# Weight parts moved from GpSimd to VectorE, late query blocks and fewer fillers in a fused perceiver block

## Chip, cores and metric

The kernel runs on the eight cores of one Trainium2 chip. Each core computes 33 query tokens of one of two batch elements; nothing is exchanged between the cores. The metric is the device time in microseconds of the slowest core, the median of several runs.

## What is computed

Three residual layers follow one another on x (2 x 128 x 512), each on a layer norm of its input. D is 512, there are 16 heads of 32, and the context has 2048 rows.

```
q = LN(x) @ Wq + bq ; k = ctx @ Wk + bk ; v = ctx @ Wv + bv      (per head of 32)
x = x + softmax(q k^T / sqrt(32)) v @ Wo + bo
Q,K,V = LN(x) @ W_Q^T, W_K^T, W_V^T                               (per token, 16 x 32)
x = x + softmax(Q) @ (softmax(K^T) @ V)                           (within a token)
n = LN(x) ; n' = n shifted by one token
r = sigmoid((mu_r n + (1-mu_r) n') @ W_r^T) ; k = relu((mu_k n + (1-mu_k) n') @ W_k^T)^2
x = x + r * (k @ W_v^T)
```

## The kernel before

All data are float32. Where more precision is wanted than one pass of TensorE gives, an operand is split: ScalarE copies it to the reduced type (the high part), and the low part is the difference. The weights w_q, w_k, f_r and f_v of the second and third layer are split into three bf16 parts: ScalarE writes part 0, someone subtracts it from the weight in place (the *rest*), ScalarE copies the rest as part 1, and someone subtracts again and writes part 2 (the *last*). The parts of w_q and f_r are made by VectorE in two halves of 1024 columns (`weight_rest` L818, `weight_last` L824); those of w_k and f_v by GpSimd in four pieces of 512 columns (L1245 and L1255 for w_k, L1259 and L1264 for f_v).

**Prologue.** TensorE runs warm-up products (L288), the mean and variance of x (L298), then the queries: for each of four blocks m of 128 features, the weights `wq_sb` times the centred x `cen0` (L494), eight passes a block in the trace (two for each float32 product). VectorE multiplies the result by 1/std (L923) and adds the bias for each of the four heads in the block (L926), writing the block-diagonal `q_blk`. `absorbed(h)` multiplies the key weights by `q_blk` for two blocks (L344): keys are never made, the logits are ctx times this product `qp`. ScalarE and VectorE split `qp` into high and low part (L660, L844) and each context tile `ct` likewise (L650, L850). The order on TensorE is three query blocks, `absorbed(0)`, the fourth block, then the 16 key tiles of the first half of the heads (`logits`: three groups of four passes, L368, L372, L376), with `absorbed(1)` and the key bias (L354) behind tile 1. SP's queue brings x, the four query blocks, the first half of the key weights, and the context in five loads, the first two of two tiles each.

**Middle.** The second half's logits follow, then the weighted sums of both halves (L406, L407, L412), during which the weights of the later layers are loaded and split. Behind weighted tile 5 of the second half come the softmax sums and the first half's head outputs (L448), behind tile 10 half of the output projection (`output_half`, L485), behind tile 12 the mean of the half-done residual (L298), which waits for VectorE's L1025. `weighted_last` ends the last two tiles dt by dt (L462 to L464), and between them projects the second half's values (L448); for each dt VectorE must have scaled the sums into `u_sb` (L1037). On VectorE the order is written out by hand, and everything ahead of L1037 in that order delays it: f_r's rests, the residual L1025, the mean L1028, the centring L1029 and f_r's last parts. Then come the heads' outputs (L752, L1041), the mean of y (L479) and the rest of the output projection.

**Tail.** The second and third layer are chains of short steps. TensorE runs `stay_busy` products (L294) where it would wait: among others four ahead of L593 and seven ahead of the `f_k` projection (L308). The latter waits for `mix_k`, which the first `shares` on VectorE sets (L1162). The third layer then needs f_r's parts (L320) and f_v's (L332, L320).

Of the kernel before, what the change touches and what calls it, by code (L numbers as in the profile page):

```python
# [30 lines left out]
Q_BANKS = (0, 1, 3, 3)  # L31
# [25 lines left out]
CT_LOADS = ((0, 2), (2, 4), (4, 8), (8, 12), (12, 16))  # L57
# [8 lines left out]
def perceiver(nc, x, cols, consts, bv, wq, wkt, ctx_t, ctx_r, wv, wo, w_q, w_k, w_v, f_k, f_r, f_v, out):  # L66
    with ExitStack() as ctx:
# [6 lines left out]
        def place(name, shape, dt=F32):  # L74
# [73 lines left out]
        at[0] = s_at  # L148
        cen0 = place("cen0", [P, KT, TP])
        sq0 = place("sq0", [P, KT, TQ])  # L150
        xn0 = place("xn0", [P, KT, TQ])
# [57 lines left out]
            "in_x in_cols in_const in_bv eps_set avg_set ones_set pad_set dve_chain act_chain mix_set bk_set "  # L209
# [15 lines left out]
        rest_set = {n: sem("rests_" + n) for n in w_parts}  # L225

# [18 lines left out]

        block = ctx.enter_context(nc.Block())

        @block.sync
        def _(sp):
            sp.dma_start(x_t[:, :, :], x).then_inc(S["in_x"], 16)  # L250
            for m in range(KT):
                sp.dma_start(wq_sb[:, m, :, :], wq[:, m, :, :]).then_inc(in_wq[m], 16)
                if m == 1:
                    sp.dma_start(colt[:, :, :], cols).then_inc(S["in_cols"], 16)

            def key_weights(h):
                sp.dma_start(wkt_sb[:, h * MPH:(h + 1) * MPH, :], wkt[:, h * MPH:(h + 1) * MPH, :]).then_inc(in_wkt[h], 16)

            key_weights(0)
            for i, (a, b) in enumerate(CT_LOADS):  # L260
                sp.dma_start(ct_raw[:, a:b, :, :], ctx_t[:, a:b, :, :]).then_inc(in_ct[i], 16)
                if i == 1:
                    key_weights(1)
            sp.dma_start(const[:, :, :], consts).then_inc(S["in_const"], 16)
            for i, (a, b) in enumerate(CR_LOADS):
                sp.dma_start(cr_raw[:, a:b, :], ctx_r[:, a:b, :]).then_inc(in_cr[i], 16)
# [17 lines left out]
        def _(pe):  # L284
# [50 lines left out]
            def absorbed(h):  # L335
# [4 lines left out]
                for i in range(MPH):  # L340
                    m = h * MPH + i
                    pe.wait_ge(S["q_set"], HPT * (m + 1))
# [15 lines left out]
            def logits(h, t):  # L358
# [3 lines left out]
                if h == 0 and t % 2 == 0:  # L362
                    pe.wait_ge(S["ct_hi_set"], t // 2 + 1)
# [5 lines left out]
                if h == 0 and t % 2 == 0:  # L369
                    pe.wait_ge(S["ct_lo_set"], t // 2 + 1)  # L370
# [119 lines left out]
            def queries(m):  # L490

                pe.wait_ge(in_wq[m], 16)
                for kt in range(KT):
                    last = pe.matmul(ps[:, Q_BANKS[m], m * TP:(m + 1) * TP], wq_sb[:, m, kt, :], cen0[:, kt, :],  # L494
                                     start=kt == 0, stop=kt == KT - 1)
# [57 lines left out]
            pe.wait_ge(rest_set["w_k"], 2 * KT)  # L553
# [4 lines left out]
            pe.wait_ge(rest_set["w_q"], 4)  # L558
# [28 lines left out]
            stay_busy(4, 0)  # L587
# [28 lines left out]
            stay_busy(7, 7)  # L616
# [7 lines left out]
            pe.wait_ge(rest_set["f_r"], 4)  # L624
            pe.wait_ge(S["mix_split"], 1)
            project_parts(3, "f_r", mix_parts).then_inc(S["r_mm"], 1)
            pe.wait_ge(rest_set["f_v"], 2 * KT)
# [5 lines left out]
        def _(act):  # L633
# [14 lines left out]
            def context_t_high(pair):  # L648
                act.wait_ge(in_ct[load_of(2 * pair, CT_LOADS)], 16)
                act.activation(ct_hi[:, 2 * pair:2 * pair + 2, :, :], ct_raw[:, 2 * pair:2 * pair + 2, :, :],  # L650
                               ACT.Copy).then_inc(S["ct_hi_set"], 1)
# [37 lines left out]

            act.wait_ge(S["eps_set"], 1)  # L690
            load_table(ACT.Sqrt)
            deviation(0)
            load_table(ACT.Exp)
            context_t_high(0)
            absorbed_high(0, 0)
            absorbed_high(0, 1)
            for t in range(NKT):
                if t % 2 == 0 and t // 2 + 1 < PAIRS:
                    context_t_high(t // 2 + 1)
                scores(0, t)  # L700
                if t == 1:
# [33 lines left out]
            for name in ("w_q", "w_k"):  # L735
                for half in range(2):
                    weight_part(name, 1, half)
            for name in ("f_r", "f_v"):
                for half in range(2):
# [588 lines left out]
```

## Time and profile before

| | us |
|---|---|
| median of 3 runs (162.3 to 163.75) | 162.67 |
| the profiled execution | 162.81 |
| its span (slowest core) | 161.0 |
| TensorE busy | 149.2 (93%) |
| VectorE busy | 120.4 (75%) |
| ScalarE busy | 81.3 (51%) |
| GpSimd busy | 29.3 (18%) |
| one key tile of logits, 12 passes, in the chain | 1.45 |
| absorbing two blocks (L344 x16), in the chain | 1.80 |
| key bias (L354 x8), in the chain | 0.90 |
| centring L1029, 132 columns | 1.11 |
| another subtraction of 132 columns (L832) | 0.30 |
| ScalarE's first copy of a weight half (L688), two | 1.99 |

The busy times are shares of the slowest core's span. Busy TensorE is not TensorE at its best: it is busy at half clock as well, and the granted clock (1.00 is 2.4 GHz, 0.50 is 1.2 GHz) has to be read beside it. VectorE isn't the busiest engine, but its order decides when some inputs of TensorE are ready.

### The profile page before, as it was taken

The page shows a single profiled execution, that of the slowest core. Times are in us where ns is not written, and L with a number is a line of the kernel's source. Part 1 is how long each engine was busy: PE and PEld are TensorE (multiplying, and loading weights), DVE is VectorE, ACT ScalarE, POOL GpSimd, SP SyncE. Part 2 cuts the span into 40 slices and gives each one's busy share as a digit, 9 for nine tenths or more (in the row PEclk, how much of TensorE's full clock was granted, in tenths as well). Part 3 has the DMA queues.
Part 4 walks back from the last instruction along what each step waited for, and adds up shares of the span by engine and source line. Part 5 has one row for each costly group of instructions (what it writes and reads, how often), then busy time and mean ns, then how long its engine had stood idle before and what let it go on. Part 6 is the DMA issues. An engine that isn't in the chain of part 4 may idle for free.

```text
span 161.0 us, 3111 instructions; the slowest of 8 cores (156.6 to 161.0 us)
## 1 busy us (share of the span) xinstructions
PE 149.2 (93%) x1281; PEld 143.3 (89%) x1281; DVE 120.4 (75%) x220; ACT 81.3 (51%) x138; POOL 29.3 (18%) x41
## 2 busy tenths in 40 slices
PE   7399999998999999999999999999884899989992
PEld 7299999998998999999999999999874799856892
DVE  0335956679699999793999889999895355877484
ACT  3405474676686488712855832850936104555310
POOL 3040000000000000020000094019999600000000
PEclk9957999999999999999999999999998799997799
DMA  4999999991000000049998001507150000000000
GB/s 52 273 248 421 326 313 352 350 342 69 2 2 4 0 0 0 4 155 287 305 297 326 2 4 24 236 0 265 16 244 0 0 2 4 4 0 0 0 4 17
DMA packets 4189, 19.93 MB, mean 124 GB/s; under 512 B 848, under 2 KB 976, under 8 KB 2256
## 3 DMA queue, kind: packets, MB, share of 16 engines
q1 hardware_dynamic: 4176, 19.74, 37.7%
q8 instruction: 10, 0.16, 0.4%
q14 instruction: 3, 0.02, 0.1%
HBM read 19.68 MB, written 0.07 MB: 123 GB/s over the span
## 4 chain that ended last, share of the span: by engine, by line
PE 63%; DVE 23%; ACT 5%; DMA 4%; issue 3%; SPq 0%; DVEq 0%; ACTq 0%
PE ps L372 9%; PE ps L376 8%; PE ps L368 8%; PE ps L412 5%; PE ps L406 5%; PE ps L407 5%; DMA wq_sb<-in_wq 4%; PE ps L494 4%; PE ps L308 3%; DVE f_r_sb L818 3%; DVE f_r_parts L824 3%; PE ps L344 3%; PE ps L294 3%; PE ps L320 2%; DVE rs L904 2%
## 5 line engine op out<-in xcount | busy, mean ns | idle before, releaser
L406 PE MATMUL ps<-p_hi,cr_hi 128*128 128x264 f32 x120 | 31.0, 289 | 0.0
L407 PE MATMUL ps<-p_hi,cr_lo 128*128 128x264 f32 x120 | 30.4, 284 | 0.0
L407 PEld LDWEIGHTS ps<-p_hi,cr_lo 128*128 128x128 f32 x120 | 22.7, 189 | 0.0
L406 PEld LDWEIGHTS ps<-p_hi,cr_hi 128*128 128x128 f32 x120 | 22.6, 188 | 0.0
L372 PE MATMUL ps<-qp_hi,ct_lo 128*128 128x264 f32 x128 | 20.9, 285 | 0.5 <-DVE ct_lo L850 0.5
L368 PE MATMUL ps<-qp_hi,ct_hi 128*128 128x264 f32 x128 | 21.3, 288 | 0.0
L376 PE MATMUL ps<-qp_lo,ct_hi 128*128 128x264 f32 x128 | 20.7, 283 | 0.0
L666 ACT ACTIVATE sc<-ps 128x264 f32<-128x264 f32 x32 | 12.5, 391 | 14.6 <-PE ps L376 13.9
L412 PE MATMUL ps<-p_lo,cr_hi 128*128 128x264 f32 x120 | 19.5, 284 | 0.0
L372 PEld LDWEIGHTS ps<-qp_hi,ct_lo 128*128 128x128 f32 x128 | 17.6, 188 | 0.7 <-DVE ct_lo L850 0.7
L368 PEld LDWEIGHTS ps<-qp_hi,ct_hi 128*128 128x128 f32 x128 | 17.6, 188 | 0.1
L376 PEld LDWEIGHTS ps<-qp_lo,ct_hi 128*128 128x128 f32 x128 | 17.6, 188 | 0.0
L412 PEld LDWEIGHTS ps<-p_lo,cr_hi 128*128 128x128 f32 x120 | 16.6, 188 | 0.0
L679 ACT ACTIVATE p_hi<-sc 128x528 fp32r<-128x528 f32 x16 | 10.2, 640 | 9.7 <-PE ps L412 9.5
L889 DVE TENSOR_TENSOR p_lo<-sc,p_hi 128x528 fp32r<-128x528 f32 x16 | 11.5, 720 | 1.4 <-ACT p_hi L679 1.1
L850 DVE TENSOR_TENSOR ct_lo<-ct_raw,ct_hi 128x1024 fp32r<-128x1024 f32 x8 | 9.8, 1224 | 3.7 <-ACT ct_hi L650 3.7
L866 DVE TENSOR_TENSOR top<-top,sc 128x528 f32<-128x528 f32 x12 | 8.6, 715 | 4.2 <-ACT sc L666 4.1
L672 ACT ACTIVATE sc<-sc 128x528 f32<-128x528 f32 x16 | 10.1, 640 | 2.3 <-DVE sc L885 2.3
L650 ACT ACTIVATE ct_hi<-ct_raw 128x1024 fp32r<-128x1024 f32 x8 | 8.4, 1054 | 5.4 <-DMA ct_raw<-in_ctx_t 5.4
L1236 POOL TENSOR_TENSOR res<-x_t,colt 128x132 f32<-128x132 f32 x1 | 0.6, 619 | 57.7 <-PE ps L376 57.7
L885 DVE TENSOR_TENSOR sc<-sc,shift 128x528 f32<-128x528 f32 x16 | 10.8, 703 | 0.2
L856 DVE TENSOR_TENSOR cr_lo<-cr_raw,cr_hi 128x1024 fp32r<-128x1024 f32 x8 | 9.8, 1222 | 1.0 <-ACT cr_hi L655 0.9
(202 smaller groups left out, 274.9 us busy)
## 6 DMA issues: line engine op xcount, KB each, us to landing
cr_raw<-in_ctx_r SPq DMA_DIRECT2D x4, 1024.0 KB, 23.1
ct_raw<-in_ctx_t SPq DMA_DIRECT2D x3, 1024.0 KB, 15.5
wq_sb<-in_wq SPq DMA_DIRECT2D x4, 256.0 KB, 6.7
wkt_sb<-in_wkt SPq DMA_DIRECT2D x2, 512.0 KB, 9.7
ct_raw<-in_ctx_t SPq DMA_DIRECT2D x2, 512.0 KB, 9.8
w_q_sb<-in_w_q SPq DMA_DIRECT2D x1, 1024.0 KB, 7.3
w_k_sb<-in_w_k SPq DMA_DIRECT2D x1, 1024.0 KB, 10.1
wv_sb<-in_wv SPq DMA_DIRECT2D x1, 1024.0 KB, 13.2
```

The costliest lines, as they stand in the source:

```text
L368: pe.matmul(o, ct_hi[:, t, kt, :], qp_hi[:, kt, c], start=kt == 0, stop=False)
L372: pe.matmul(o, ct_lo[:, t, kt, :], qp_hi[:, kt, c], start=False, stop=False)
L376: last = pe.matmul(o, ct_hi[:, t, kt, :], qp_lo[:, kt, c], start=False, stop=kt == KT - 1)
L406: pe.matmul(o, cr_hi[:, t, d], hi, start=t == 0, stop=False)
L407: pe.matmul(o, cr_lo[:, t, d], hi, start=False, stop=False)
L412: last = pe.matmul(o, cr_hi[:, t, d], lo, start=False, stop=t == NKT - 1)
L666: act.activation(sc[:, h, t, :], ps[:, n % 2, 0:HC], ACT.Copy).then_inc(S["s_set"], 1)
L672: act.activation(src, src, ACT.Exp, scale=SCALE).then_inc(S["p_set"], 1)
L679: act.activation(p_hi[:, g % SLOTS, :, :], sc[:, h, 2 * pair:2 * pair + 2, :], ACT.Copy).then_inc(S["p_hi_set"], 1)
L850: dve.tensor_tensor(ct_lo[:, o, :, :], ct_raw[:, o, :, :], ct_hi[:, o, :, :].bitcast(F32), ALU.subtract).then_inc(S["ct_lo_set"], 1)
L885: dve.tensor_tensor(o, o, tiles_over(shift[:, h, :], 2), ALU.add).then_inc(S["sub_set"], 1)
L889: dve.tensor_tensor(p_lo[:, h, 2 * pair:2 * pair + 2, :], sc[:, h, 2 * pair:2 * pair + 2, :], p_hi[:, (h * PAIRS + pair) % SLOTS, :, :].bi ...
```

## The change

1. **Weights.** GpSimd keeps only the rests of w_k, as `key_rest(0..1)` after w_q's last parts and `key_rest(2..3)` after the value bias. w_k's last parts go to VectorE in two halves, before the residual L1025; f_r's last parts move behind it. f_v's rests and lasts go to VectorE in pieces of 512 columns: rests 0 and 1 before the first L1037, 2 and 3 after the second, last 0 after the third; lasts 1 and 2 after the residual of the first layer, last 3 after the second `shares`. One addition to the running sum is moved ahead of a low part, and the sum over wo ahead of another. ScalarE's copies of the weights are reordered to match. New semaphores `last_set` count the last parts alone.
2. **Prologue.** x is normalised before the queries, so that the bias is added straight from PSUM; VectorE adds it for two heads of a block and ScalarE for the other two. Blocks 2 and 3 are computed behind key tile 3, `absorbed(1)` and the key bias behind tile 5. The first two context tiles come in loads of one tile and are split one by one. SP's order is x, query blocks 0 and 1, first key weights, context tiles 0, 1, 2 to 3, query blocks 2 and 3, tiles 4 to 7, second key weights, the rest. The small column load goes to ScalarE's queue. Each load of query weights, key weights and context reads one contiguous piece of memory. Eight warm-up products are added ahead of the queries and three ahead of `absorbed(0)`.
3. **Fillers.** Four `stay_busy` products become two, seven become four.

In the diff, `pe`, `act`, `dve` and `pool` are TensorE, ScalarE, VectorE and GpSimd; the `weight_part` calls are ScalarE's, the `weight_rest`, `weight_last` and `value_` calls VectorE's, the `key_rest` calls GpSimd's.

```diff
-CT_LOADS = ((0, 2), (2, 4), (4, 8), (8, 12), (12, 16))
+CT_LOADS = ((0, 1), (1, 2), (2, 4), (4, 8), (8, 12), (12, 16))
+CT_PARTS = ((0, 1), (1, 2), (2, 4), (4, 6), (6, 8), (8, 10), (10, 12), (12, 14), (14, 16))
+CT_AT = (0, 1, 2, 4, 6, 8, 10, 12)
+LATE_QUERIES = 3
+LATE_ABSORBED = 5
...
             variances(0, 2)
-            pe.wait_ge(S["cen_set"], 1)
-            for m in range(KT - 1):
+            warm_up(WARM_UPS + 2)
+            pe.wait_ge(S["xn_set"], 1)
+            for m in range(MPH):
                 queries(m)
+            warm_up(WARM_UPS // 2)
             absorbed(0)
-            queries(KT - 1)
             for t in range(NKT):
                 logits(0, t)
-                if t == 1:
+                if t == LATE_QUERIES:
+                    for m in range(MPH, KT):
+                        queries(m)
+                if t == LATE_ABSORBED:
                     absorbed(1)
                     key_bias()
...
-            stay_busy(4, 0)
+            stay_busy(2, 0)
...
-            stay_busy(7, 7)
+            stay_busy(4, 7)
...
+            def query_heads(m):
+                act.wait_ge(S["q_mm"], m + 1)
+                for j in range(HPT // 2, HPT):
+                    o = slice(HD * j, HD * (j + 1))
+                    act.activation(q_blk[o, m, j, :], tokens(Q_BANKS[m])[o, m, :], ACT.Identity,
+                                   bias=colt[o, BQ, m:m + 1]).then_inc(S["q_set_act"], 1)
...
+            for half in range(2):
+                weight_part("w_q", 1, half)
+            for half in range(2):
+                weight_part("f_r", 0, half)
+            weight_part("w_k", 1, 0)
+            for half in range(2):
+                weight_part("f_r", 1, half)
+            weight_part("w_k", 1, 1)
+            for part in range(2):
                 for half in range(2):
-                    weight_part(name, 1, half)
+                    weight_part("f_v", part, half)
...
+            def value_rest(kt):
+                dve.wait_ge(part_set["f_v"], kt * 2 // KT + 1)
+                dve.tensor_tensor(w_sb["f_v"][:, kt, :], w_sb["f_v"][:, kt, :], w_parts["f_v"][:, 0, kt, :],
+                                  ALU.subtract).then_inc(rest_set["f_v"], 1)
...
             for half in range(2):
                 weight_rest("f_r", half)
+            for half in range(2):
+                weight_last("w_k", half)
             dve.wait_ge(S["y_mm"], 1)
             dve.wait_ge(S["res_set"], 1)
             dve.tensor_tensor(res[:, :, :], res[:, :, :], tokens(6), ALU.add).then_inc(S["res_half"], 1)
+            for half in range(2):
+                weight_last("f_r", half)
...
-            dve.wait_ge(S["pv_mm"], PAIRS + 3)
-            for half in range(2):
-                weight_last("f_r", half)
-
+            value_rest(0)
+            value_rest(1)
             for dt in range(KT):
...
+                if dt == 1:
+                    value_rest(2)
+                    value_rest(3)
+                if dt == 2:
+                    value_last(0)
...
             pool.wait_ge(S["wo_sum"], 1)
             pool.tensor_tensor(wo_mean[:, :, :], over(wo_sum[:, :], P), tiles_over(avg[:, :], MPH),
                                ALU.mult).then_inc(S["wo_mean"], 1)
+            pool.wait_ge(last_set["w_q"], 2)
+            key_rest(0)
+            key_rest(1)
             pool.wait_ge(S["a_set"], HPT)
...
+            key_rest(2)
+            key_rest(3)
```

## Rows read from the trace of the kernel before

**Rows 1.** The page's head.

```profile
span 161.0 us, 3111 instructions; the slowest of 8 cores (156.6 to 161.0 us)
```

**Rows 2.** Spans and granted clocks of the cores.

```profile
core 1: 159.5 us, clock 0.975
```

**Rows 3.** Waits of core 5: engine, line, releaser; total, times, longest.

```profile
PE ps L448 <- DVE u_sb L1037: 2.8, 1, 2.8
...
PE ps L494 <- DMA wq_sb<-in_wq: 2.0, 1, 2.0
...
PE ps L298 <- DVE res L1025: 0.5, 1, 0.5
```

**Rows 4.** Timeline of VectorE, 88 to 132: start, duration, line, operation.

```profile
91.32 0.70 DVE L898 TENSOR_TENSOR acc<-acc,sc 128x528 f32<-128x528 f32 x1
...
94.01 3.26 DVE L898 TENSOR_TENSOR acc<-acc,sc 128x528 f32<-128x528 f32 x2
...
99.13 1.21 DVE L818 TENSOR_TENSOR w_q_sb<-w_q_sb,w_q_parts 128x1024 f32<-128x1024 f32 x1
...
110.73 1.03 DVE L1019 TENSOR_TENSOR acc<-acc,rs 128x264 f32<-128x264 f32 x1
111.69 4.28 DVE L818 TENSOR_TENSOR f_r_sb<-f_r_sb,f_r_parts 128x1024 f32<-128x1024 f32 x2
...
118.30 4.17 DVE L824 TENSOR_TENSOR f_r_parts<-f_r_sb,f_r_parts 128x1024 bf16<-128x1024 f32 x2
```

**Rows 5.** Timeline of GpSimd, same stretch: first and last of four groups.

```profile
92.36 5.94 POOL L1245 TENSOR_TENSOR w_k_sb<-w_k_sb,w_k_parts 128x512 f32<-128x512 f32 x4 [22.96 <-PE ps L412]
...
121.36 5.49 POOL L1264 TENSOR_TENSOR f_v_parts<-f_v_sb,f_v_parts 128x512 bf16<-128x512 f32 x4
```

**Rows 6.** Timeline of TensorE, core 5, 99 to 131.

```profile
122.87 0.84 PE L448 MATMUL ps<-u_sb,wv_sb 128*128 128x132 f32 x4 [2.78 <-DVE u_sb L1037]
...
128.78 0.66 PE L479 MATMUL ps<-a_t,wo_mean 128*128 128x96 f32 x4 [0.61 <-issue]
```

**Rows 7.** The same stretch of core 4.

```profile
121.59 0.72 PE L448 MATMUL ps<-u_sb,wv_sb 128*128 128x132 f32 x4 [2.78 <-DVE u_sb L1037]
...
125.94 0.66 PE L479 MATMUL ps<-a_t,wo_mean 128*128 128x96 f32 x4 [0.61 <-issue]
```

**Rows 8.** Windows of core 5: busy time by engine, granted clock, DMA share, GB/s.

```profile
8.00:10.00 2.00, 2.00 (x10) 2.00 (x11) 0.05 (x1) 0.03 (x1) 1.17 (x2) 0.50 0.90 240
...
124.00:126.00 2.00, 2.00 (x11) 2.00 (x11) 0.43 (x1) 0.00 (x0) 2.00 (x3) 0.50 0.00 0
```

**Rows 9.** Timeline of TensorE, core 5, 0 to 24.

```profile
7.82 5.41 PE L494 MATMUL ps<-cen,wq_sb 128*128 128x96 f32 x24 [2.00 <-DMA wq_sb<-in_wq]
13.02 2.52 PE L344 MATMUL ps<-q_blk,wkt_sb 128*128 128x132 f32 x16
...
16.19 0.73 PE L368 MATMUL ps<-qp_hi,ct_hi 128*128 128x264 f32 x4
...
21.80 0.75 PE L368 MATMUL ps<-qp_hi,ct_hi 128*128 128x264 f32 x4
```

**Rows 10.** The same stretch of core 1.

```profile
5.84 1.92 PE L494 MATMUL ps<-cen,wq_sb 128*128 128x96 f32 x16
```

**Rows 11.** Timeline of VectorE, core 5, 0 to 16.

```profile
11.79 1.03 DVE L926 TENSOR_SCALAR q_blk<-xn,colt 32x33 f32<-32x33 f32 x4
```

**Rows 12.** Timeline of ScalarE, core 5, 0 to 16.

```profile
13.42 1.06 ACT L650 ACTIVATE ct_hi<-ct_raw 128x1024 fp32r<-128x1024 f32 x1 [5.39 <-DMA ct_raw<-in_ctx_t]
```

**Rows 13.** Timeline of core 5, 131 to 161: fillers and what follows them.

```profile
142.82 1.04 PE L294 MATMUL ps<-w_q_parts 128*128 128x512 bf16 x4
...
147.15 3.13 PE L294 MATMUL ps<-w_q_parts 128*128 128x512 bf16 x7
...
148.15 0.43 DVE L1162 TENSOR_TENSOR xmix<-cen_parts,mix 128x264 f32<-128x264 f32 x1
```

**Rows 14.** The same stretch of TensorE in core 0.

```profile
145.93 1.68 PE L294 MATMUL ps<-w_q_parts 128*128 128x512 bf16 x7
```

More of the change, by code:

```diff
@@ L30 @@
 WARM_UPS = 6
-Q_BANKS = (0, 1, 3, 3)
+Q_BANKS = (0, 1, 2, 3)
 NKT = LK // P
@@ L693, in _ @@
             load_table(ACT.Exp)
+            act.wait_ge(S["in_cols"], 16)
+            act.wait_ge(S["zero_set"], 2)
+            for m in range(MPH):
+                query_heads(m)
             context_t_high(0)
@@ L697, in _ @@
             for t in range(NKT):
-                if t % 2 == 0 and t // 2 + 1 < PAIRS:
-                    context_t_high(t // 2 + 1)
+                if t in CT_AT:
+                    context_t_high(CT_AT.index(t) + 1)
                 scores(0, t)
-                if t == 1:
+                if t == LATE_QUERIES:
+                    for m in range(MPH, KT):
+                        query_heads(m)
+                if t == LATE_ABSORBED:
                     absorbed_high(1, 0)
@@ L734, in _ @@
                 high_parts(1, pair)
-            for name in ("w_q", "w_k"):
-                for half in range(2):
-                    weight_part(name, 1, half)
-            for name in ("f_r", "f_v"):
-                for half in range(2):
-                    weight_part(name, 0, half)
-            for name in ("f_r", "f_v"):
-                if name == "f_v":
-                    act.wait_ge(S["pv_mm"], PAIRS + 5)
-                for half in range(2):
-                    weight_part(name, 1, half)
+            for half in range(2):
[7 more added lines that the diff above has]
+            for part in range(2):
+                for half in range(2):
+                    weight_part("f_v", part, half)
             load_table(ACT.Sqrt)
@@ L932, in _ @@
             absorbed_low(0, 1)
[L933 to L934 removed]
             for t in range(NKT):
[L936 to L938 removed]
+                if t in CT_AT:
+                    context_t_low(CT_AT.index(t) + 1)
+                if t == LATE_QUERIES:
+                    for m in range(MPH, KT):
+                        query_columns(m)
+                if t == LATE_ABSORBED:
                     absorbed_low(1, 0)
@@ L1025, in _ @@
             dve.tensor_tensor(res[:, :, :], res[:, :, :], tokens(6), ALU.add).then_inc(S["res_half"], 1)
+            for half in range(2):
+                weight_last("f_r", half)
             dve.wait_ge(S["res_half"], 1)
@@ L1319 @@
     out = nc.dram_tensor("out", [P, KT, TQ], F32, kind="ExternalOutput").ap()
-    perceiver(nc, out=out, **args)
+    ctx_t = [args.pop(f"ctx_t{i}") for i in range(len(CT_LOADS))]
+    ctx_r = [args.pop(f"ctx_r{i}") for i in range(len(CR_LOADS))]
+    perceiver(nc, ctx_t=ctx_t, ctx_r=ctx_r, out=out, **args)
     r = run_bass_kernel_spmd(nc, maps, core_ids=list(range(CORES)))
```

135 lines of the change are left out of this document (68 added, 67 removed).

## The prediction

> **What bounds the kernel now.** All times are of core 5, the slowest, unless said. Its span is 161.0 us, the fastest core's 156.6 [rows 1]. The table of cores comes first, because the kernel is timed by its slowest core: core 1, which the sum needs too, takes 159.5 [rows 2]. Then the waits: the page shows TensorE busy almost everywhere, so a gain must shorten its work, speed its clock or fill one of its few waits. Three matter: 2.8 us before the projection of the second half (L448) for VectorE's scaled sums (L1037), 0.5 us for the residual (L1025), 2.0 us for the first query weights [rows 3].
>
> VectorE's timeline tells why L1037 is late. An addition of 528 columns takes 0.70 us, but two take 3.26; the subtraction of a weight half of 1024 columns takes 1.21 (1.14 from start to start), but the same form later takes 2.14, and the last parts of f_r 2.08 each [rows 4]. The slow ones lie under GpSimd's subtractions of weights, four groups of four, the first 5.94 us long, the last 5.49 [rows 5]; the fast ones lie where GpSimd is idle. The late L1037 also costs clock: from the first L448 to L479 core 5 needs 5.9 us [rows 6], core 4 4.35 for the same work [rows 7], and in core 5 the granted clock then stands at 0.50, the level of 1.2 GHz [rows 8]. So 1.55 us more are lost there.
>
> **Prologue.** Core 5 starts its queries at 7.82, makes 24 passes in 5.41 us, and starts the first logits at 16.19 and those of the third key tile at 21.80 [rows 9]. The clock stands at 0.50 in the queries [rows 8]; at full clock 16 such passes take 1.92, 0.12 each [rows 10].
> After the change only two query blocks stand ahead. Taken from the same start 7.8 (same weights, same place in the queue; the added normalisation of one VectorE operation and the eight warm-ups lie inside the 2.0 us of waiting): 16 passes 1.9 at full clock, the heads 2 x 0.26 on each of two engines instead of 4 x 0.26 [rows 11], 0.5; the 16 absorbing passes, about 0.12 each, 1.9; ScalarE's copy of the first half of them, overlapping them by half, 0.4. Logits start at 12.5. Both operands must be there: the two-tile context load lands at 13.42 today, with 2.1 MB at and ahead of it [rows 12]. In the new order 1.1 MB bring the key weights and 1.35 MB one context tile; in proportion that is 7.0 and 8.6. The other bound is no earlier landing at all: the key weights are there by 13.02 today [rows 9]. I take 9.5 and 10.5, since the first transfers have a fixed part; neither binds. At 13.0 they would cost 2.7 us.
> From 12.5 to the end of the sixth tile: six tiles at 1.45 (four in 5.8), 8.7; 0.5 for the staggered parts of the first; 0.7 because tiles 2 and 3 are split after tile 0's scores are copied and the low part follows 1.1 us of ScalarE and 1.2 of VectorE; two late query blocks 1.9; absorbing 1.8; key bias 0.9: 27.0. Today the third tile starts at 21.8 to 22.0 [rows 9] and the sixth ends 5.8 later, 27.8. Gain 0.8 to 0.9, far less than the 3.7 us by which logits start earlier, since the late query blocks are moved and not removed. Loads sit past one another in SP's queue: context tiles 4 to 7 come behind the late query weights (3.6 MB), the second key weights behind them (4.1 MB); their users come at 20 and 23 us. In proportion to today's first 13 us, 4.1 MB would take until 26, but today the load rate rises after the first transfers and no later tile is waited for, so I book nothing and keep 1.5 us as the bound. The column load goes to ScalarE's queue ahead of its first table load, with 4 us idle behind it: nothing. Core 1 starts its queries at 5.84 [rows 10] and gains nothing here.
>
> **Weights.** In today's time, at L1037: taken away is GpSimd's load under VectorE. Two additions 3.26 to 1.4 and the fold with them, 2.7 in all; f_r's rests 4.28 to 2.3, its last parts 4.17 to 2.3 [rows 4]; centring and one low part, 1.0 together: 7.6 us. Added ahead of L1037: the last parts of w_k, 2 x 1.14, half of f_v's rests, 2 x 0.6, and one wait of about 1.0 for ScalarE's second w_k copy, which now stands behind f_r's: 4.5. An addition moved into a gap gives 0.7. L1037 starts at 122.4 - 7.6 + 4.5 - 0.7 = 118.6, and TensorE needs it from 119.6 (the 2.8 us end at 122.87 [rows 6], less 0.5 for the residual, now ready at 114.1). So the 2.8 go, with 0.5 us to spare once L1037's own 0.4 is counted. Behind the first L1037 come three pieces of f_v ahead of the heads' outputs and three after them, 0.6 each. The first three are hidden by TensorE's groups of 0.7 to 1.2 between the L1037s, the next two by w_k's projection (1.9), for which VectorE waits, the last by f_k's; I cost them at nothing, and without cover at 0.6 each. ScalarE's copies of f_v now end just as its table load must start; a late one would cost up to 1. Two GpSimd subtractions still meet the scaling at L1019, 1.03 today [rows 4], and perhaps one f_r rest. For the second I take one uncontended; contended it is 1.0 later, which uses the slack up and costs 0.5.
> The Trainium skill (SBUF — State Buffer, Who interferes with whom) calls the port pair shared by VectorE and GpSimd an exclusive lock. By that rule each meeting could cost a whole GpSimd subtraction, L1037 would start near 119.6, and some 0.6 us of the wait would stay. The trace agrees in kind: 2.14 where 1.14 was enough.
> Where the half clock follows the wait, it goes too: 1.55 more in core 5.
>
> **Fillers.** The four at 142.8 take 1.04, 0.26 each; two fewer give 0 to 0.5, the rest being the wait for the query rows; I take 0.45 as VectorE follows at once. The seven at 147.15 take 3.13 with the clock down, while their successor's data is ready at 148.6 [rows 13]; core 0 takes 1.68 for them [rows 14]. With four, the successor starts 1.2 us earlier, but at the half clock that today's fillers sit out, so 0.6 remains in core 5, and 0.15 at full clock.
> The Trainium skill (TensorE: Matmul & The Clock Gate, Part 1) says that half rate is TensorE's default and that activity lifts it. By that rule removing fillers could cost more clock than time saved; this is the rival *Clock* below. The trace bears it in part, as core 5's seven took nearly twice core 0's.
>
> **Sum.** Core 5: 161.0 - 0.9 - 2.8 - 0.5 - 1.55 - 0.45 - 0.6 = 154.2. Core 1, with no gain ahead and no half clock after L448: 159.5 - 2.8 - 0.5 - 0.45 - 0.6 = 155.15. The slowest of eight will be such a core, with some chance of a half-clock stretch: 155.5. Launch and end lie 1.8 around the profiled span (162.81); that execution stands 0.14 above the median 162.67. Forecast 157.3.
>
> **Rivals.**
> - *As forecast* (0.62): 157.3, its own range 156.0 to 158.8.
> - *More* (0.06): the loads, each now one piece of memory, land sooner and no core drops its clock: 155.0 to 156.
> - *Clock* (0.11): fewer fillers let some core fall to half rate once more. A stretch like core 5's in the seven fillers costs 3.13 - 1.68 = 1.5: 158.8. For it: core 5 fell with all seven in place; against it: core 0 didn't, and both go on with dense work.
> - *Prologue* (0.06): loads bind or the added warm-ups run at half clock (16 x 0.22 = 3.5 instead of 1.9). 1.5 to 2.7 worse: 159 to 160.
> - *L1037 still late* (0.10): ScalarE's copies or remaining meetings hold VectorE until 121 to 122. Of the 2.8 and 1.55, 1 to 3 stay: 158.5 to 160.5.
> - *Slower* (0.05): the slow VectorE operations are not GpSimd's doing. Then nothing is saved, and VectorE carries the added w_k parts at 2.1 each and f_v rests at 1.05: 6.3 us plus the wait before L1037 of 1.0. TensorE's wait grows from 2.8 to 10, less 2.0 gained elsewhere: 168. With p for a weight half, 3.1 p + 1.0 is added ahead of L1037 and 7.8 x (2.1 - p) saved; the kernel gets slower once the first is over the second by those 2.0, at p = 1.6. Against it stand two equal forms at 1.14 and 2.14 [rows 4].
> - That the change doesn't do what it says (late blocks whose bank collides, say) would show as the prologue rival.
>
> **Numbers.** A difference under about 1% (1.6 us) can't be told from none. Faster by more: all but the slower case and a part of *L1037 still late*, 0.91; within: 0.05, from that part and the slower case near its turning point; slower: 0.04. The range takes in the forecast, the clock and most of the prologue and late cases: 155.6 to 160.2.
>
> **What would show it.** Right: no wait at L448 for VectorE and none for the residual; additions at 0.70 and weight halves at 1.14 throughout 92 to 118; logits starting at 12 to 13, and the sixth tile ending near 27; GpSimd near 11 us busy. Wrong: weight halves still at 2.1; waits of ct_hi or the key weights on their loads after 11 us; a granted clock of 0.50 in 8 to 12 or after 142 in more cores than now.

## The result and the profile after

The changed kernel takes 158.37 us (median of 4 executions, 157.69 to 159.15), the kernel before on the same chip 162.68. The ratio is 0.973, with a 95% interval of 0.966 to 0.980. The forecast was 157.3, in a range of 155.6 to 160.2. Ratios, here and below, leave out executions in which one die (four cores) ran at a lower clock than the other, and those more than 1.5% above the kernel's fastest; the medians of `e3_fillers_only`, `e5_gpsimd_reads` and `e7_layout_only` below hold many such executions and stand too high for that reason. *A core at full clock* is one whose mean granted clock is 0.996 or more.

The page of the changed kernel. In the third row each digit is a fortieth of the span, in tenths of the full clock.

```profile
span 155.9 us, 3145 instructions; the slowest of 8 cores (153.2 to 155.9 us)
PE 148.6 (95%) x1298; PEld 143.5 (92%) x1298; DVE 118.4 (76%) x220; ACT 84.0 (54%) x147; POOL 10.6 (7%) x29
PEclk9999999999999999999999999999999999985799
```

The profiled execution took 157.69. Its span of 155.9 answers to the 161.0 of [rows 1]. GpSimd fell to 10.6 us busy. The clock row has one dip, at slices 36 to 38, in the tail.

The cores of the same execution:

```profile
...
core 2: 153.2 us, clock 0.996
core 3: 155.9 us, clock 0.978
core 4: 155.5 us, clock 0.978
core 5: 153.2 us, clock 1.000
...
```

Before, two cores were at full clock throughout: core 4 ended at 156.6, core 0 at 159.2; the others ended at up to 161.0. Now a core at full clock takes 153.2. The time is set by cores 3 and 4, which end 2.7 and 2.3 us later at a lower clock.

The waits of TensorE in core 3, in us in total, times, longest, against [rows 3]:

```profile
...
PE ps L495 <- issue: 1.0, 1, 1.0
PE ps L388 <- DVE ct_lo L897: 0.9, 2, 0.5
```

The 2.8 us at L464 (L448 before), the 0.5 for the residual and the 2.0 for query weights are gone. The wait ahead of L495 has grown from 0.6 to 1.0, and where there was one wait of 0.5 for the low part of a context tile, there are two.

VectorE's timeline of core 3 (start, duration, operation, and in brackets the idle time before it with its releaser), against [rows 4]:

```profile
99.62 2.78 DVE L870 TENSOR_TENSOR w_q_parts<-w_q_sb,w_q_parts 128x1024 bf16<-128x1024 f32 x2
...
107.02 1.04 DVE L1069 TENSOR_TENSOR acc<-acc,rs 128x264 f32<-128x264 f32 x1
107.98 2.35 DVE L854 TENSOR_TENSOR f_r_sb<-f_r_sb,f_r_parts 128x1024 f32<-128x1024 f32 x2
...
112.40 1.22 DVE L870 TENSOR_TENSOR w_k_parts<-w_k_sb,w_k_parts 128x1024 bf16<-128x1024 f32 x1 [0.94 <-ACT w_k_parts L708]
...
113.74 2.35 DVE L870 TENSOR_TENSOR f_r_parts<-f_r_sb,f_r_parts 128x1024 bf16<-128x1024 f32 x2
...
116.34 0.30 DVE L1083 TENSOR_TENSOR res_cen<-res,std 128x132 f32<-128x132 f32 x1
116.67 1.29 DVE L858 TENSOR_TENSOR f_v_sb<-f_v_sb,f_v_parts 128x512 f32<-128x512 f32 x2
117.88 0.42 DVE L1089 TENSOR_TENSOR u_sb<-ps,rs 128x264 f32<-128x264 f32 x1
```

The pairs of weight halves from f_r on take 2.35 and two f_v pieces 1.29, the centring 0.30 instead of 1.11. One pair does not reach that: w_q's last parts take 2.78, the first of them 1.64, since GpSimd's product for `wo_mean` (L1308, two inputs) now lies under it, at 99.17 for 1.01. L1089 (L1037 before) starts at 117.88 and is done at 118.30; TensorE begins its user L464 at 118.73 without a wait. GpSimd in the same core:

```profile
102.48 2.28 POOL L1304 TENSOR_TENSOR w_k_sb<-w_k_sb,w_k_parts 128x512 f32<-128x512 f32 x2 [2.30 <-DVE w_q_parts L870]
...
105.47 2.29 POOL L1304 TENSOR_TENSOR w_k_sb<-w_k_sb,w_k_parts 128x512 f32<-128x512 f32 x2
```

Its four pieces of w_k take 1.14 each; before they took 5.94 together [rows 5]. They lie under VectorE's reciprocals, which read PSUM, and under its scaling from PSUM that follows the first. The second pair's end meets the scaling at 107.02, which still takes 1.04.

The prologue of TensorE in core 3, against [rows 9]:

```profile
7.86 1.92 PE L510 MATMUL ps<-xn,wq_sb 128*128 128x96 f32 x16
...
10.32 1.97 PE L360 MATMUL ps<-q_blk,wkt_sb 128*128 128x132 f32 x16
12.63 0.92 PE L384 MATMUL ps<-qp_hi,ct_hi 128*128 128x264 f32 x4 [0.34 <-ACT qp_hi L680]
...
27.10 0.74 PE L384 MATMUL ps<-qp_hi,ct_hi 128*128 128x264 f32 x4
```

All eight cores start their queries between 7.49 and 7.86 and at full clock, where before they started between 5.84 and 7.82 and drifted apart with their waits for loads; six of them ran at half clock somewhere between 8 and 20. The logits start at 12.63, and they are resumed at 27.10, behind six tiles, the late query blocks, the second absorbing and the key bias. In all cores this seventh tile starts at 26.70 to 27.10; before it started at 26.46 (core 4) to 29.13 (core 6).

The tail by stretches (us; busy us and count of PE, PEld, DVE, ACT, POOL; granted clock, DMA share, GB/s), core 3 and then core 2:

```profile
136.00:140.00 4.00, 3.41 (x23) 2.51 (x22) 3.26 (x14) 1.77 (x7) 0.00 (x0) 0.89 0.00 0
140.00:144.00 4.00, 4.00 (x16) 2.92 (x15) 2.33 (x9) 2.04 (x6) 0.00 (x0) 0.50 0.00 0
144.00:148.00 4.00, 4.00 (x28) 3.82 (x26) 2.76 (x8) 1.71 (x3) 0.00 (x0) 0.75 0.00 0
```

```profile
136.00:140.00 4.00, 3.42 (x27) 2.59 (x26) 2.91 (x13) 1.43 (x5) 0.00 (x0) 1.00 0.00 0
140.00:144.00 4.00, 3.30 (x23) 2.67 (x25) 3.66 (x12) 2.30 (x7) 0.00 (x0) 1.00 0.00 0
```

From about 139.2 to 146 core 3 is at 0.50, the level of 1.2 GHz. It runs the same instructions as core 2, which is at 1.00 there and ends 2.7 us earlier. Of the 2.7 core 3 was 0.4 behind before the fall, so a fall costs 2.3, as it does in core 4, which was not behind. Core 4 is at 0.50 in the same stretch, and core 0, at 0.63 from 140 to 144, has a shorter fall. In the kernel before, cores 1, 3, 5 and 7 fell between 144 and 152, with all fillers in place.

### The profile page after: what moved, and what is told of

It is laid out like the page before. It is cut to its first block, busy times and chain, and to the rows that moved or that the text cites. A ratio compares the mean times of both kernels' runs of the same rounds, so it can differ in the third digit from the quotient of the medians.

```text
span 155.9 us, 3145 instructions; the slowest of 8 cores (153.2 to 155.9 us)
## 1 busy us (share of the span) xinstructions
PE 148.6 (95%) x1298; PEld 143.5 (92%) x1298; DVE 118.4 (76%) x220; ACT 84.0 (54%) x147; POOL 10.6 (7%) x29
## 4 chain that ended last, share of the span: by engine, by line
PE 83%; DVE 7%; ACT 6%; issue 2%; POOL 0%; DVEq 0%; POOLq 0%
PE ps L422 9%; PE ps L428 9%; PE ps L423 9%; PE ps L388 9%; PE ps L392 8%; PE ps L384 8%; PE ps L303 4%; PE ps L323 3%; PE ps L464 2%; PE ps L335 2%; PE ps L501 2%; PE ps L510 2%; PE ps L360 2%; DVE cr_lo L903 2%; DVE ct_lo L897 2%
## 5 line engine op out<-in xcount | busy, mean ns | idle before, releaser
L686 ACT ACTIVATE sc<-ps 128x264 f32<-128x264 f32 x32 | 12.5, 392 | 14.3 <-PE ps L392 13.7
L897 DVE TENSOR_TENSOR ct_lo<-ct_raw,ct_hi 128x1024 fp32r<-128x1024 f32 (+1 forms) x9 | 9.9, 1104 | 4.3 <-ACT ct_hi L671 4.3
L671 ACT ACTIVATE ct_hi<-ct_raw 128x1024 fp32r<-128x1024 f32 (+1 forms) x9 | 8.7, 962 | 0.4 <-DMA ct_raw<-in_ctx_t 0.3
L945 DVE TENSOR_TENSOR acc<-acc,sc 128x528 f32<-128x528 f32 x12 | 8.4, 704 | 0.1
```

What stands on the lines that cost most here:

```text
L686: act.activation(sc[:, h, t, :], ps[:, n % 2, 0:HC], ACT.Copy).then_inc(S["s_set"], 1)
L897: dve.tensor_tensor(ct_lo[:, o, :, :], ct_raw[:, o, :, :], ct_hi[:, o, :, :].bitcast(F32), ALU.subtract).then_inc(S["ct_lo_set"], 1)
```

## The experiments

The questions: do the weights, the prologue and the fillers each bring what the sum gave them; is it GpSimd's reading that slows VectorE; and what are the half-clock stretches worth, and can they be held off? Each kernel was compared with the kernel before on its own chip; chips differ by about 1%, so kernels of different sets are compared by their ratios.

**The weights alone** (`e1_weights_only`): the weight part of the diff put on the kernel before; prologue and fillers as before.

> The kernel before with the weight part of the change alone. Theory A (the gain is the sum of separate parts, and the weights carry most of it): the waits at L448 (2.8) and for the residual (0.5) go in every core, weight halves on VectorE take 1.14, and the half-clock stretch after L448 goes with them; ScalarE's late table load gives 0.36 back. A core that is never at half clock falls from 156.6 to 153.7. The prologue's spread between cores stays (first logits 14.4 to 17.2), so the slowest is about 158 and the run 159.5 to 160. Theory B (most of the gain is that the new prologue puts all cores in step and keeps their clock up): the run is near 161.5.

Measured: 160.19 us, ratio 0.974 (0.969 to 0.980). The first wait of core 1:

```profile
PE ps L345 <- DMA wkt_sb<-in_wkt: 1.8, 1, 1.8
```

The 2.8 us wait for the scaled sums and the wait for the residual are gone in every core, and no core falls to half clock between 116 and 132, where three did before; the waits for the loads stay. A core at full clock ends at 153.4 at the earliest (expected 153.7). The weight part works by itself, and its ratio can't be told from the whole change's 0.973. What prologue and fillers add to it in time lies within the intervals. By the ratio it would take 158.4 on the chip of the result, a little better than the 159.5 to 160 expected.

**The prologue alone** (`e2_prologue_only`).

> The kernel before with the new prologue alone. Theory A: first logits at 12.6 in all cores within 0.4, the sixth key tile ends near 27.1, the 2.8 us wait before the second half's projection stays; the run is 161.5 to 162.3. Theory B: about 159.5.

Measured: 161.77 us, ratio 0.985 (0.979 to 0.991). The first logits start at 12.3 to 13.1 in all cores (expected: within 0.4), the seventh tile at 26.7 to 27.6, and the wait for the scaled sums is the old one, with its new line number:

```profile
PE ps L464 <- DVE u_sb L1075: 2.8, 1, 2.8
```

By the ratio that is about 160.2 on the chip of the result, between the two theories (161.5 to 162.3, and 159.5). Core 7, at full clock, ends at 157.1, where core 4 before ended at 156.6: the core whose first logits came earliest (14.37) gains nothing from the new prologue. Core 0, also at full clock before, had its first logits at 16.03 and ended at 159.2, so such a core gains. And the slowest core gains: the cores no longer start as far apart, and none runs at half clock between 6 and 20. Six cores still fall behind the 2.8 us wait, between 120 and 128.

**The fillers alone** (`e3_fillers_only`): four become two and seven become four on the kernel before.

```diff
-            stay_busy(4, 0)
+            stay_busy(2, 0)
 ...
-            stay_busy(7, 7)
+            stay_busy(4, 7)
```

> The kernel before with fillers 4 to 2 and 7 to 4 alone. Theory A: an undisturbed core gains 0.45 from the first group and nothing from the second, whose successor waits for its data; 162.2. Theory C (fewer fillers let more cores fall to half clock in the tail, 2.7 us a fall): no gain or worse, 162.7 to 163.5, and lower granted clocks behind 135 us.

Measured: median 166.04 us, ratio 0.998 (0.992 to 1.004). There is no gain to be seen, but the 162.2 of the first theory would be a ratio of 0.997, so this run can't tell the theories apart.

**The change with the old fillers** (`e4_after_old_fillers`): the diff above, the other way round.

> The changed kernel with the old fillers (4 and 7). Theory A: 0.45 slower than the changed kernel in an undisturbed core (153.2 becomes 153.6), 158.8. Theory C: the fall to half clock in the tail, which each execution of the changed kernel shows in some core, gets rarer, and the run is at or below 158.

Measured: 159.22 us, ratio 0.965 (0.958 to 0.973), which can't be told from the changed kernel's 0.973. Its core 5, at full clock, ends at 153.6, that is 0.4 later than 153.2: the 0.45 booked for 4 to 2 is there in a core, but not in the time. By its ratio it would take 157.0 on the chip of the result, where the first theory has 158.8 and the second at most 158. As the changed kernel's own ratios are 0.973 and 0.968 (`e6_gpsimd_writes`), this shows only that fewer fillers brought no gain. Weights and prologue alone give 2.6% and 1.5%, together 4.1%, and 3.5% are measured for both here; so they add up within the intervals.

**GpSimd reading beside VectorE** (`e5_gpsimd_reads`): eight two-input subtractions behind `key_rest(3)`, whose result nobody uses.

```diff
+            for n in range(8):
+                if n:
+                    pool.wait_ge(S["extra"], n)
+                pool.tensor_tensor(top[...], w_sb["w_v"][:, 0, :], w_sb["w_v"][:, 1, :],
+                                   ALU.subtract).then_inc(S["extra"], 1)
```

> The changed kernel, with eight extra two-input subtractions of 128x512 float32 on GpSimd (from w_v's columns into the score maximum's buffer, which is dead by then; their result is used by nothing), right behind key_rest(3), from about 107.3. Theory (the tempo of VectorE's weight halves is set by whether GpSimd runs subtractions beside them): GpSimd's eight take about 1.6 each, 107.3 to 120; the six halves on VectorE behind that take about 2.1 each instead of 1.14, the first two f_v pieces more than 0.6, so the first u_sb eviction starts at about 122 instead of 117.5, TensorE waits some 3 to 4 us for it at L464, and the time is 161 to 162.5 against 158.4 of the changed kernel. Rival (GpSimd was not what made the halves slow in the kernel before; the place of the work was): halves stay at 1.14 to 1.21, no wait at L464, time 158 to 159.

Measured: median 166.5 us, ratio 1.007 (1.002 to 1.013); the executions that the ratio rests on take 163.9 to 166.1. GpSimd, VectorE and TensorE of core 6:

```profile
107.40 16.16 POOL L1323 TENSOR_TENSOR top<-w_v_sb 128x512 f32<-128x512 f32 x8
...
107.66 4.52 DVE L854 TENSOR_TENSOR f_r_sb<-f_r_sb,f_r_parts 128x1024 f32<-128x1024 f32 x2
112.11 4.54 DVE L870 TENSOR_TENSOR w_k_parts<-w_k_sb,w_k_parts 128x1024 bf16<-128x1024 f32 x2
...
121.31 1.05 DVE L1083 TENSOR_TENSOR res_cen<-res,std 128x132 f32<-128x132 f32 x1
...
124.63 0.76 DVE L1089 TENSOR_TENSOR u_sb<-ps,rs 128x264 f32<-128x264 f32 x2
...
125.10 0.72 PE L464 MATMUL ps<-u_sb,wv_sb 128*128 128x132 f32 x4 [2.81 <-DVE u_sb L1089]
```

Eight instructions bring everything back: the halves at 2.26 instead of 1.17, the centring at 1.05, the wait of 2.8, and a wait of 1.9 for the residual (its sum is made at 116.57 instead of 113.54), behind which this core runs at half clock. I had expected 161 to 162.5; the meeting costs more than I took from [rows 4, 5], and falls of the clock follow the waits (seven of eight cores are below full clock between 116 and 124). A VectorE half of 1.14 now takes 2.26, as much as itself and one GpSimd piece of 1.14 together; a GpSimd piece takes 2.02.

**GpSimd writing beside VectorE** (`e6_gpsimd_writes`): 20 memsets of the same 512 columns in the same place.

> The changed kernel with 20 extra memsets of 128x512 float32 on GpSimd at the same place as the subtractions of e5_gpsimd_reads, some 10 us of GpSimd work that reads nothing from SBUF. If it is GpSimd's reading of two SBUF operands that holds VectorE up: halves stay near 1.14, no wait at L464, time as the changed kernel (158 to 159). If any GpSimd work in SBUF holds it up: halves near 2, the wait at L464 back, 161 or more.

Measured: 158.40 us, ratio 0.968 (0.963 to 0.973). Core 6:

```profile
107.37 11.66 POOL L1323 MEMSET top<- 128x512 f32 x20
...
107.66 2.35 DVE L854 TENSOR_TENSOR f_r_sb<-f_r_sb,f_r_parts 128x1024 f32<-128x1024 f32 x2
```

11.66 us of writes under VectorE's subtractions cost it nothing: 2.35, as without them. So writes alone do VectorE's two-input operations no harm, and work that also reads two operands from SBUF does; GpSimd work that reads one was not tried. The Trainium skill (SBUF — State Buffer, Who interferes with whom) says the same: a VectorE instruction with two SBUF inputs contends with a GpSimd instruction that reads SBUF, not with one that only writes it. Both traces agree.

**The layout of the inputs alone** (`e7_layout_only`): every load reads one contiguous piece; queues and order as before.

> The kernel before with only the layout of the inputs changed: each load of the query weights, the key weights and the context reads one contiguous piece of DRAM; order, queues and everything else as before. If it is the late query blocks and the order of loads that brought the first logits forward, nothing moves: the waits of the first query block (2.0) and of the key weights stay within 0.3 us, time 162.3 to 163. If the contiguous pieces land sooner and that is what removed those waits, the query wait shrinks and the first logits start up to 2 us earlier.

Measured: median 166.15 us of four, the fastest 162.63; there is no ratio. The profile of single cores can still be read. The waits for query weights are at most 0.84 and absent in three cores, where before they were 0.69 to 2.00 in every core. Core 4, whose queries before took 16 passes, a wait of 0.88 and 8 passes:

```profile
5.85 3.32 PE L494 MATMUL ps<-cen,wq_sb 128*128 128x96 f32 x24
10.11 2.07 PE L344 MATMUL ps<-q_blk,wkt_sb 128*128 128x132 f32 x16 [0.94 <-DMA wkt_sb<-in_wkt]
```

But the wait has partly moved to the key weights (0.94 to 4.16, before at most 2.12). The first logits start at 13.6 to 17.9, before at 14.4 to 17.2. Both theories missed: the layout does speed up the first loads, which I had given to the order of the loads alone, and it doesn't bring the logits forward reliably. The even start at 12.3 to 12.6 needs more of the new prologue; whether that is the order of the loads or the late query blocks, and whether the layout has a part in it, no run tells apart. What the layout is worth in time stays open.

**Three more fillers in the gap ahead of the value rows** (`e9_gap_filled`), where TensorE idles 0.58 us at 136.

```diff
             stay_busy(4, 6)
 ...
+            stay_busy(3, 0)
             pe.wait_ge(S["v_rows_t"], HPT)
```

> The changed kernel with three more filler matmuls (stay_busy) ahead of the wait for the value rows, where TensorE idles 0.58 us at 136.0 in each core, right before the stretch in which some cores of every execution go at half clock (139 to 145 in two or three cores, 2.7 us each). If the idle time there decides whether the clock falls: hardly a core shows a stretch at 0.50 behind 137, the slowest core ends at 153.2 to 154.5 and the time is 155 to 156.5. If the short gaps are not what it depends on (the sparse small products at 137 to 141 do, or nothing that a filler changes): as many cores at half clock as before, time 157.7 to 158.8, and each core's undisturbed span stays at 153.2 to 153.4 since the fillers lie in idle time.

Measured: 156.48 us, ratio 0.950 (0.946 to 0.955). Core 3, its fillers in the gap, and then its tail by stretches:

```profile
136.42 0.81 PE L309 MATMUL ps<-w_q_parts 128*128 128x512 bf16 x3
137.17 0.46 PE L606 MATMUL ps<-const,v_t 32*128 32x32 f32 x5
```

```profile
136.00:140.00 4.00, 4.00 (x29) 2.69 (x28) 3.47 (x14) 1.96 (x7) 0.00 (x0) 1.00 0.00 0
140.00:144.00 4.00, 3.46 (x24) 2.55 (x23) 3.08 (x10) 2.14 (x6) 0.00 (x0) 1.00 0.00 0
```

No core of the profiled execution falls between 136 and 148, and the mean clock is 0.989 or more in all 40 cores of the five executions behind the ratio. The transposes of v start 0.98 behind the start of the head sums (137.17 - 136.19), as in the changed kernel (136.97 - 136.00): the three products lie wholly in idle time, and they take 2 us off the time. What still sets the cores apart here is not the clock: core 0 ends at 155.0 and core 4 at 153.1, since core 0 starts its queries at 8.15 instead of 7.50, and from its last VectorE instruction to the end of its span 3.2 us pass instead of 2.0.

**No fillers at all** (`e10_no_fillers`): all four calls of `stay_busy` out.

> The changed kernel without any filler matmul (all four stay_busy calls out; 13 matmuls of 128x512). If the fillers hold the clock: stretches at half clock in most cores from about 133 on, some cores with two, each 1.5 to 2.7 us, time 159.5 to 162. If they do nothing for it: the same time as the changed kernel or 0.4 to 0.8 us less, since two fillers (0.60) stand ahead of the products at 137.4 and some of the three of 0.8 at 133.3 delay the group sum.

Measured: 161.01 us, ratio 0.978 (0.973 to 0.983). Core 3:

```profile
136.00:140.00 4.00, 2.80 (x20) 2.51 (x21) 3.01 (x13) 1.50 (x6) 0.00 (x0) 0.84 0.00 0
140.00:144.00 4.00, 3.06 (x13) 2.67 (x13) 2.58 (x9) 2.15 (x6) 0.00 (x0) 0.50 0.00 0
144.00:148.00 4.00, 4.00 (x21) 4.00 (x21) 3.14 (x9) 1.81 (x3) 0.00 (x0) 0.50 0.00 0
```

All eight cores fall to 0.50 in the tail, for 10 to 14 us, and the mean clocks of all 32 cores of the four executions are as low (0.952 to 0.968). Count the cores whose mean clock is 0.979 or below, which in the profiled executions with the new prologue and without long waits ahead is a long fall in the tail:

| kernel | cores, in the executions behind the ratio |
|---|---|
| no fillers | 32 of 32 |
| the change as made, with `e6_gpsimd_writes` (same TensorE program) | 21 of 56 |
| the old number of fillers (`e4_after_old_fillers`) | 6 of 32 |
| three more in the gap (`e9_gap_filled`) | 0 of 40 |
| the same three, with the edits of `b3_gap_table` or `b2_split_fixed` below | 0 of 96 |

So the fillers hold the clock, and where they stand counts: five more behind the gap did less than three in it. Whether the removed ones did a part of it is not shown: over all executions the counts are 25 of 64 and 10 of 48, and a long fall comes in most executions of both. The gap fillers keep off long falls, not every fall: in `b3_gap_table` cores 0 and 2 are at 0.57 from 140 to 144 and end at 154.1 and 154.5, the others at 153.0 to 153.9.

**A try at the best version** (`b1_best`): the gap fillers, plus three edits against the waits that remained.

```diff
-CT_PARTS = ((0, 1), (1, 2), (2, 4), (4, 6), ...
-CT_AT = (0, 1, 2, 4, 6, 8, 10, 12)
-CR_FIRST = (9, 11, 13, 15)
+CT_PARTS = ((0, 1), (1, 2), (2, 3), (3, 4), (4, 6), ...
+CT_AT = (0, 1, 2, 3, 5, 7, 9, 11, 13)
+CR_FIRST = (8, 10, 12, 14)
 ...
-            for part in range(2):
-                for half in range(2):
-                    weight_part("f_v", part, half)
-            load_table(ACT.Sqrt)
+            for half in range(2):
+                weight_part("f_v", 0, half)
+            load_table(ACT.Sqrt)
+            for half in range(2):
+                weight_part("f_v", 1, half)
```

> The changed kernel with the three fillers of e9_gap_filled, ScalarE's Sqrt table loaded between its f_v parts 0 and 1 instead of after them, context tiles 2 and 3 split singly, and the context row splits of the first half one tile earlier (at tiles 8, 10, 12, 14). By the waits of the changed kernel's undisturbed cores: the wait of 0.95 at L495 goes back to 0.6 or less (0.36), the two waits for ct_lo (0.44 and 0.45) go. An undisturbed core ends at about 152.0 to 152.3 instead of 153.2; with the half-clock stretch (2.7) in some core, the slowest ends at 154.8 and the time is about 156.8 to 157.3, ratio to the kernel before 0.963 to 0.967. Rival: the logits are paced by ScalarE's copies rather than by ct_lo, and those waits turn into others: only the 0.36 comes, time 157.7 to 158.2.

Measured: 163.49 us, ratio 0.993 (0.990 to 0.997), 7 us above `e9_gap_filled` on the same chip. Neither theory held (156.8 to 157.3, rival 157.7 to 158.2); the waits of core 3 say why.

```profile
PE ps L384 <- ACT ct_hi L672: 3.0, 3, 1.0
PE ps L388 <- DVE ct_lo L899: 2.6, 4, 0.7
```

My list of tiles puts the later splits at tiles 5, 7, 9, ..., one tile later than the changed kernel's 4, 6, 8. Each then starts one tile ahead of its use instead of two, and 1.05 of ScalarE plus 1.2 of VectorE behind a copy of the scores don't fit into one tile of 1.45. This kernel has the gap fillers, and yet 22 of its 88 cores have a mean clock of 0.979 or below: in the profiled execution four cores fall between 30 and 50, among these waits, and core 2 falls a second time, between 146 and 152, in the tail. So the gap fillers are no guarantee.

**The gap fillers and the table load** (`b3_gap_table`), without the edits of the context tiles.

> The changed kernel with the three fillers of e9_gap_filled ahead of the value rows, and ScalarE's Sqrt table loaded between its copies of f_v part 0 and part 1 instead of behind both. If the table load sets the wait ahead of L495: that wait goes from 1.0 back to 0.6 and everything behind it comes 0.36 earlier, an undisturbed core ends at 152.8 (153.1 with the fillers alone), time 156.1 against 156.5. If the second half of part 1 then ends too late for VectorE's value_last and a new wait of L495 comes from a_t's other half: no change, 156.5.

Measured: 156.02 us, ratio 0.955 (0.949 to 0.960). The wait is back at 0.6 in all cores:

```profile
PE ps L495 <- issue: 0.6, 1, 0.6
```

In time it can't be told from `e9_gap_filled`. A core at full clock ends at 152.9 at best instead of 153.1: of the 0.36 some 0.2 arrives.

**The context tiles split at the right place** (`b2_split_fixed`): `b3_gap_table` with `CT_AT = (0, 1, 2, 3, 4, 6, 8, 10, 12)` and `CR_FIRST` unchanged.

> b3_gap_table with context tiles 2 and 3 split singly, and the splits behind them at the same tiles as in the changed kernel (0, 1, 2, 3, 4, 6, 8, 10, 12; b1_best had the later ones one tile too late, and the row splits earlier). If the misplaced splits alone made b1_best slow: its 5.6 us of waits for ct_hi and ct_lo are gone, and so is the wait at tile 2 (0.44); an undisturbed core ends at 152.3, time 155.6 to 155.8. Rival: a part for each of tiles 2 and 3 costs ScalarE and VectorE an instruction more, so that the part at tile 3 is late for tile 4 by up to 0.4 and the gain is nothing: 156.1.

Measured: 155.05 us, ratio 0.950 (0.944 to 0.955), against 156.02 of `b3_gap_table` on the same chip. In core 4:

```profile
PE ps L388 <- DVE ct_lo L899: 0.5, 1, 0.5
```

One of the two waits is gone, cores end at 152.0 to 152.8, and the places of the splits were the whole fault of `b1_best` (this kernel takes back both the later context splits and the earlier row splits, so what each cost is not told apart). This is the fastest version measured, though by its ratio it can't be told from `e9_gap_filled` on another chip. It beats both kernels.

## Why the prediction held, and where it didn't

**The weights** held in every term that can be read. The slow operations of VectorE were GpSimd's doing, shown from both sides: with GpSimd's subtractions taken away they are fast, with some put back (`e5_gpsimd_reads`) they are slow. The wait of 1.0 for ScalarE's second w_k copy is 0.94. I had L1037 at 118.6 and TensorE in need of it at 119.6, both in the old prologue's time; less the prologue's 0.9 that is 117.7 and 118.7, and 117.88 and 118.73 were measured, with 0.43 of slack against 0.5. The reading of the rule by which a meeting would leave 0.6 of the wait did not come true, because little still meets GpSimd: the scaling, as forecast, and the first of w_q's last parts, which took 1.64 instead of 1.14 and was not forecast. "Weight halves at 1.14 throughout" is wrong by that one. The rule itself stands, and `e5_gpsimd_reads` shows it at full price.

**ScalarE's f_v copies** "now end just as its table load must start; a late one would cost up to 1". It did cost, 0.36, and I had left it out of the sum:

```profile
121.23 1.28 ACT L660 ACT_TABLE_LOAD   x1
...
122.75 0.47 ACT L788 ACTIVATE a_t<-ps 32x66 f32<-32x66 f32 x2
```

The last f_v copy waits for VectorE's f_v rests, which now stand behind the second L1089; the table load follows it, and ScalarE's half of `a_t` starts at 122.75 where VectorE's starts at 122.39. With the table load moved ahead the wait is 0.6 again.

**The prologue** held: logits at 12.63 against 12.5, the end of the sixth tile and what follows it at 27.10 against 27.0, and the split wait of tiles 2 and 3 is 0.45 against 0.7. Key weights and context never bind. Nor did the longer warm-up run at half clock. The gain per core was rightly small for the two cores that the sum used: core 5's seventh tile moves from 27.71 to 26.70 (1.0 against 0.9), core 1's not at all (26.86). But it isn't the same for all: core 6 gains 2.3 (29.13 to 26.84) and core 4 loses 0.45. That the prologue evens the cores out, which is what the slowest core gains by, is not in the forecast, and so the term was too small for the time: alone it gives 1.5%, or 2.4 us, where the sum has 0.9 for core 5 and nothing for core 1.

**The fillers** failed in part. Four to two: 0.45 was booked, and a core at full clock has it. Seven to four: 0.6 was booked, for core 1 too, although the text had 0.15 for a core at full clock; such a core gains nothing, since `mix_k` is still awaited (0.5) behind the four. Neither experiment, on the old kernel or on the new one, shows a gain in time, though 0.45 us would be 0.3% and within the interval of both; that the clock takes back what the removals give would fit, but is not shown.

**The clock** is the step that was mis-sized. The rival *Clock* was priced as 3.13 - 1.68 = 1.5, the difference of the seven fillers alone. But a fall slows what stands ahead of and behind them too. The same eight products in core 3 and then in core 2 of the changed kernel:

```profile
139.24 2.05 PE L624 MATMUL ps<-g_m,v_rows 128*128 128x128 f32 x8
...
138.86 1.13 PE L624 MATMUL ps<-g_m,v_rows 128*128 128x128 f32 x8
```

From these products to the last VectorE instruction of the kernel core 3 takes 14.64 and core 2 12.34, so the whole stretch costs 2.3 (core 4, with 14.62, the same). The other 0.4 of the 155.9 - 153.2 = 2.7 lay ahead of it. The chance was mis-sized as well: 0.11 for what happens in some core of all four executions. And its condition, that it is the missing fillers that let a core fall, is not borne out: four cores of the kernel before fell in the tail with every filler in place, against three now, and cores fall in five of six executions with the old fillers put back.

The sum for core 1, 155.15, was 1.75 too high: it ended at 153.4. The forecast calls it a core with "no half clock after L448", but its seven fillers, in the kernel before, say otherwise (core 0 took 1.68 [rows 14]):

```profile
144.67 3.07 PE L294 MATMUL ps<-w_q_parts 128*128 128x512 bf16 x7
```

So its half-clock stretch (0.60 from 144 to 148) stood in the 159.5, and only 0.6 was taken off for it. About 1 us more lay at the very end, where 3.0 us passed from its last VectorE instruction to the end of its span; in core 4, and in core 1 now, 2.0 do. The errors nearly cancel: a core at full clock, 153.2, plus one fall of 2.3 gives the 155.5 of the sum (core 4), and core 3 has 155.9. So 157.3 was near 158.37 partly by luck, and 158.37 lies nearer to the 158.8 of the rival *Clock*. In the three executions without a trace the slowest core ends at 156.1 to 157.4; what those above 155.9 add to a fall at the same mean clock stays open.

The Trainium skill (TensorE: Matmul & The Clock Gate, Part 1) has half rate as the default that activity lifts. The series from no fillers to the filled gap agrees: 32 of 32 cores have a long fall, then 21 of 56, then none of 40.

## What to carry to other kernels

Look for VectorE operations with two SBUF inputs that take twice the time of their equals, and at what GpSimd reads in that moment; give such work to VectorE itself, or put GpSimd's under reads from PSUM, or leave GpSimd only writes. Price a half-clock stretch from the whole of it, in two cores of one execution that run the same instructions, and count in how many cores and executions it comes; the slowest core of eight meets even a rare one. Before thinning fillers out, look for the idle gaps that stand ahead of the falls and fill those: the products here lay in idle time and delayed nothing (0.98 against 0.97 us from the head sums to the transposes). Before putting one core in a sum, look at its own clock row and its own waits.

## What was unexpected

- Eight GpSimd subtractions (9.1 us of work alone) slow the kernel by about 4% (ratio 1.007 against 0.968 with memsets in their place), more than the whole change had gained; 11.7 us of memsets cost VectorE nothing.
- Three products of 512 columns in a gap of 0.58 us are worth about 2% (ratio 0.950 against 0.973, and against 0.968 with the memsets).
- Without fillers the clock falls near 138 in all eight cores and stays down for 10 to 14 us.
- Context splits one tile later and row splits one tile earlier than the changed kernel's cost 5.6 us of waits in one half of the logits.
